# Attention with a top-half search: weights of the second correction by halves, and several instructions in another order

**Trace summary.** One profiled execution on the slowest core, in us unless ns is written; L12 is line 12 of the kernel. 1 busy time (PEld: TensorE's weight loads), 2 busy tenths in 40 slices (PEclk: granted clock), 3 DMA queues, 4 the chain that ended last, 5 costly groups with the idle time before them and its releaser, 6 DMA issues.

```text
span 1352.6 us, 21992 instructions
## 1 busy us (share of the span) xinstructions
PE 933.3 (69%) x6024; PEld 556.6 (41%) x6024; DVE 1134.2 (84%) x3239; ACT 1098.4 (81%) x1661; POOL 751.4 (56%) x2111
## 2 busy tenths in 40 slices
PE   5852277777777777777777777726677777659897
PEld 4630133334433444333333334413333333336676
DVE  3756989999999999999999999979999999968123
ACT  2328899999999999999999999958999999963410
POOL 3005756666666666666666666655666666670102
PEclk9965556555555555666666666656666666667898
DMA  4730111011111111111111111101111111300000
GB/s 135 219 125 12 16 17 17 17 17 17 18 17 17 17 18 17 17 18 17 17 17 17 17 15 14 16 8 17 17 18 17 17 17 18 64 18 9 7 1 16
DMA packets 74152, 37.42 MB, mean 28 GB/s; under 512 B 44668, under 2 KB 67344, under 8 KB 74008
## 3 DMA queue, kind: packets, MB, share of 16 engines
q1 hardware_dynamic: 74008, 35.84, 13.9%
HBM read 27.95 MB, written 7.87 MB: 26 GB/s over the span
## 4 chain that ended last, share of the span: by engine, by line
ACT 26%; issue 20%; POOLq 20%; POOL 13%; PE 10%; DVE 8%; DVEq 1%; SPq 1%; DMA 0%; ACTq 0%
ACT signs L727 20%; POOLq L532 5%; ACT arena L738 5%; POOLq L547 4%; POOL trial L569 4%; PE ps L982 3%; PE ps L1086 3%; POOL trial L541 2%; POOLq L534 2%; POOL f_u L589 2%; POOL gain L554 2%; POOLq L566 2%; POOLq L572 1%; PE ps L922 1%; POOLq L530 1%
## 5 line engine op out<-in xcount | busy, mean ns | idle before, releaser
L727 ACT ACTIVATE signs<-arena,trial 128x1601 int8<-128x1601 f32 x512 | 829.9, 1630 | 39.9 <-POOL trial L596 29.1
L964 PE MATMUL ps<-qst,kst 74*128 74x256 bf16 (+1 forms) x832 | 302.0, 374 | 191.4 <-DVE drop L1569 125.3
L967 PE MATMUL ps<-ident_b,drop 128*128 128x128 bf16 (+1 forms) x1664 | 305.7, 286 | 0.0
L1366 DVE MAX8 cand<-y 128x8 f32<-128x228 f32 (+1 forms) x896 | 279.7, 384 | 10.1
L541 POOL TENSOR_SCALAR trial<-sgn,nunit,base 128x1 f32<-128x1 f32 x128 | 90.4, 718 | 299.5 <-ACT signs L727 299.5
L1542 DVE TENSOR_SCALAR_CACHE_REDUCE arena<-ps,shift 128x1601 f32<-128x1601 f32 x128 | 240.1, 1876 | 19.9 <-PE ps L1014 13.3
L738 ACT ACTIVATE arena<-ps 128x512 f32<-128x512 f32 (+1 forms) x448 | 220.2, 561 | 41.5 <-PE ps L967 41.3
L1014 PE MATMUL ps<-kst,qst 72*128 72x512 bf16 (+1 forms) x512 | 192.8, 529 | 88.5 <-DVE arena L1542 85.1
L1360 DVE SCALAR_TENSOR_TENSOR y<-arena,trial 128x1601 f32<-128x1601 f32 x128 | 241.2, 1884 | 10.4 <-ACT signs L727 8.1
L967 PEld LDWEIGHTS ps<-ident_b,drop 128*128 128x128 bf16 (+1 forms) x1664 | 223.2, 134 | 39.9
L982 PE MATMUL ps<-arena,V_all 128*9 128x256 f32 (+1 forms) x1664 | 211.0, 603 | 31.2 <-ACT heads_q L753 27.6
(11 more groups left out here) (188 smaller groups left out, 1150.4 us busy)
## 6 DMA issues: line engine op xcount, KB each, us to landing
kst<-k_parts SPq DMA_DIRECT2D x192, 75.0 KB
k_parts<-arena SPq DMA_DIRECT2D x12, 400.2 KB, 4.4
arena<-in_ctxT SPq DMA_DIRECT2D x4, 800.5 KB
arena<-in_ctx SPq DMA_DIRECT2D x4, 768.0 KB
qst<-q_parts SPq DMA_DIRECT2D x192, 12.0 KB
q_parts<-arena SPq DMA_DIRECT2D x36, 64.0 KB, 1.6
qst<-tops SPq DMA_DIRECT2D x128, 0.5 KB
V_all<-in_W SPq DMA_DIRECT2D x1, 1536.0 KB
```

The lines of the kernel that those rows point to most:

```text
L727: act.activation(signs[:, k, :], S_at(g, k), ACT.Sign, bias=trial[:, col(t)], scale=-1.0, accum_out=sgn[r % 2][:, col(t)]).then_inc(s_cnt[ ...
L964: pe.matmul(ps_x(x)[0:m, q:q + L], kst[0:3 * PART + 2, n % HR, c * P:c * P + m], qst[0:3 * PART + 2, n % HR, :], start=True, stop=False)
L967: mm = pe.matmul(ps_x(x)[0:m, q + t * P:q + t * P + P], drop[h * QT + t][:, c * P:c * P + m], ident_b[:], start=False, stop=(t == QT - 1))
L1366: dve.max(cand[:, k, 8 * i:8 * i + 8], y[k % 2][:, i * SEG:e])
```

**Timings so far.**

| What | Before |
|---|---|
| Time, median of three (range) | 1351.95 us (1351.92 to 1352.85) |
| Time of the profiled execution, its span | 1354.38 us, 1352.6 us |
| VectorE busy | 1134.2 us (84%) |
| ScalarE busy | 1098.4 us (81%) |
| TensorE busy (matmul) | 933.3 us (69%) |
| GpSimd busy | 751.4 us (56%) |
| One steady stage (last rounds of counting at 1129.52 and 1163.82 us) | 34.3 us |
| Chain that ended last: ScalarE, "issue", GpSimd's queue, GpSimd, TensorE, VectorE | 26, 20, 20, 13, 10, 8% |

**Reference program.**

```python
Q, K, V = heads(layernorm(x) @ Wq.T + bq), heads(ctx @ Wk.T + bk), heads(ctx @ Wv.T + bv)
scores = Q @ K.T / sqrt(8)                      # (4, 16, 256, 1601)
top, idx = top_k(scores, 800)
attn = zeros_like(scores).at[idx].set(softmax(top))
x = x + merge(attn @ V) @ Wo.T + bo
h = layernorm(x)
e = argmax(softmax(h @ Wr.T))                   # one expert of 8 for each token
y = gelu(h @ W1[e] + b1[e]) @ Wf + bf + h
out = x + (y - mean(y)) * rsqrt(var(y) + 1e-12) * gamma + beta
```

**Patch.** The weights of the second correction are computed for two tiles at a time instead of four. The first half's stand between the two halves of the first correction, the second half's between the two halves of the second correction. On ScalarE the copy of the second half's parts comes after four counting passes instead of two, and the copy of its heads after the first three exponentials. On TensorE the marks come ahead of the values' product, and the sum of the parts after the first three groups of masked scores. The output bias is added by a matmul of one row into the projection, and no longer by GpSimd to x. In the last stage, norms, transposes and the masks of the last stage stand elsewhere in their engines' orders.

```diff
--- before.py
+++ after.py
@@ -132,7 +132,8 @@
         wo = sb("wo", [P, D])
         wr = sb("wr", [P, NE])
         bqc, bkc = sb("bqc", [P, 1]), sb("bkc", [P, 1])
-        bob = sb("bob", [P, D])
+        bob = sb("bob", [1, D])
+        row1 = sb("row1", [1, P])
         eps5, eps12 = sb("eps5", [P, 1]), sb("eps12", [P, 1])
 
         ps = es.enter_context(nc.psum_tensor("ps", [P, 8, 512], F32))
@@ -297,7 +298,6 @@
         s_wf = sem("s_wf")
         s_epk = sem("s_epk")
         s_epb = sem("s_epb")
-        s_exb = sem("s_exb")
         s_hn = sem("s_hn")
         s_hb = sem("s_hb")
         s_hc = sem("s_hc")
@@ -431,7 +431,7 @@
             inputs(1)
             for dst, src in ((ranks, ranks_in), (firsts, firsts_in), (adds, adds_in), (wo, WoT), (wr, WrT)):
                 sp.dma_start(dst[:, :], src).then_inc(s_const, 16)
-            sp.dma_start(bob[:], bo.rearrange("(a d) -> a d", a=1).broadcast_to([P, D])).then_inc(s_const, 16)
+            sp.dma_start(bob[:], bo.rearrange("(a d) -> a d", a=1)).then_inc(s_const, 16)
             for b in range(B):
                 rows = slice(b * H * PART, (b + 1) * H * PART)
                 if b >= 2:
@@ -500,6 +500,7 @@
             for i in range(2):
                 pool.memset(cx[i][:, :, D:D + 1], 1.0)
             pool.memset(ones[:], 1.0)
+            pool.memset(row1[:], 1.0)
             pool.memset(eps5[:], 1e-5)
             pool.memset(eps12[:], 1e-12)
             pool.memset(c_one4[:], 1.0)
@@ -522,15 +523,16 @@
                 pool.drain()
                 pool.tensor_tensor(top_hl[:, :, 1], top_w[:], top_hl[:, :, 0], ALU.subtract).then_inc(s_tw, 1)
 
-            def weigh(f, stiff):
-
-                pool.tensor_tensor(i_off[:], f, f, ALU.mult)
-                pool.drain()
-                pool.tensor_scalar(i_off[:], i_off[:], stiff, None, ALU.add)
-                pool.drain()
-                pool.tensor_tensor(i_off[:], i_off[:], c_neg[:], ALU.pow)
-                pool.drain()
-                pool.tensor_tensor(w_off[:], f, i_off[:], ALU.mult)
+            def weigh(f, k, stiff):
+
+                i = i_off[:, k]
+                pool.tensor_tensor(i, f, f, ALU.mult)
+                pool.drain()
+                pool.tensor_scalar(i, i, stiff, None, ALU.add)
+                pool.drain()
+                pool.tensor_tensor(i, i, c_neg[:, k], ALU.pow)
+                pool.drain()
+                pool.tensor_tensor(w_off[:, k], f, i, ALU.mult)
                 pool.drain()
 
             def first_step(g, h):
@@ -541,11 +543,12 @@
                     pool.tensor_scalar(trial[:, col(t)], sgn[0][:, col(t)], nunit[:, col(t)], base[:, col(t)],
                                        ALU.mult, ALU.add).then_inc(s_thr[1], 1)
 
-            def after_first(g):
-
-                pool.tensor_scalar(f_off[:], sgn[0][:, col(g * G, G)], -1.0, AIMED, ALU.mult, ALU.add)
-                pool.drain()
-                weigh(f_off[:], STIFF0)
+            def after_first(g, h):
+
+                c, k = col(g * G + h * QT, QT), col(h * QT, QT)
+                pool.tensor_scalar(f_off[:, k], sgn[0][:, c], -1.0, AIMED, ALU.mult, ALU.add)
+                pool.drain()
+                weigh(f_off[:, k], k, STIFF0)
 
             def gains(f, h):
 
@@ -574,7 +577,7 @@
             def after_second(g):
 
                 pool.tensor_tensor(goal[:], trial[:, col(g * G, G)], unit[:, col(g * G, G)], ALU.add)
-                weigh(f_at[:], STIFF1)
+                weigh(f_at[:], slice(0, G), STIFF1)
 
             def third_step(g, h):
 
@@ -643,9 +646,10 @@
             for s in range(1, NG):
                 g = s - 1
                 first_step(g, 0)
+                after_first(g, 0)
                 first_step(g, 1)
-                after_first(g)
                 second_step(g, 0)
+                after_first(g, 1)
                 second_step(g, 1)
                 after_second(g)
                 third_step(g, 0)
@@ -656,17 +660,14 @@
 
             g = NG - 1
             first_step(g, 0)
+            after_first(g, 0)
             first_step(g, 1)
-            after_first(g)
             second_step(g, 0)
+            after_first(g, 1)
             second_step(g, 1)
             after_second(g)
             pool.wait_ge(s_ex, 16 * B)
             pool.memset(c_half, -0.5)
-            for h in range(B):
-                pool.tensor_tensor(xb[h].rearrange("p (n d) -> p n d", n=QT),
-                                   xb[h].rearrange("p (n d) -> p n d", n=QT),
-                                   bob[:].unsqueeze(1).broadcast_to([P, QT, D]), ALU.add).then_inc(s_exb, 1)
             third_step(g, 0)
             pool.wait_ge(s_st1, B - 1)
             deviation(0, B - 1, 1e-5, s_sd1)
@@ -781,15 +782,15 @@
 
             for s in range(1, NG):
                 counts(s - 1, 0, 0)
+                counts(s - 1, 0, 1)
                 if s >= 4:
                     copy_parts(s - 4, 1)
-                counts(s - 1, 0, 1)
                 counts(s - 1, 1, 0)
-                if s >= 4:
-                    heads_out(s - 4, 1)
                 counts(s - 1, 1, 1)
                 if s >= 3:
                     exps(s - 3, 0, 3)
+                if s >= 4:
+                    heads_out(s - 4, 1)
                 counts(s - 1, 2, 0)
                 if s >= 3:
                     exps(s - 3, 3, 6)
@@ -807,21 +808,21 @@
 
             g = NG - 1
             counts(g, 0, 0)
+            counts(g, 0, 1)
             copy_parts(g - 3, 1)
-            counts(g, 0, 1)
             counts(g, 1, 0)
-            heads_out(g - 3, 1)
             counts(g, 1, 1)
             exps(g - 2, 0, 3)
+            heads_out(g - 3, 1)
             for b in range(B - 1):
                 heads_back(b)
             counts(g, 2, 0)
             exps(g - 2, 3, 6)
             counts(g, 2, 1)
             exps(g - 2, 6, 9)
+            counts(g, 3, 0)
             for b in range(B - 1):
                 normed_T(b)
-            counts(g, 3, 0)
             exps(g - 2, 9, 12)
             copy_parts(g - 2, 0)
             counts(g, 3, 1)
@@ -1027,8 +1028,10 @@
             def project(h):
                 pe.wait_ge(s_hc, h + 1)
                 for t in range(QT):
-                    mm = pe.matmul(ps_chain(h)[:, t * P:t * P + P], ecnT[h][:, t * P:t * P + P], wo[:],
-                                   start=True, stop=True)
+                    pe.matmul(ps_chain(h)[:, t * P:t * P + P], ecnT[h][:, t * P:t * P + P], wo[:],
+                              start=True, stop=False)
+                    mm = pe.matmul(ps_chain(h)[:, t * P:t * P + P], row1[:], bob[:],
+                                   start=False, stop=True)
                 mm.then_inc(s_wo, 1)
 
             def normed_T(h):
@@ -1117,12 +1120,14 @@
             scores(0, 0)
 
             for s in range(NG):
+                if s >= 3:
+                    marks(s - 3)
                 if s >= 4:
                     values_of(s - 4, 1)
+                if s >= 3:
+                    exps(s - 3, 0, 3)
+                if s >= 4:
                     add_parts(s - 4, 1)
-                if s >= 3:
-                    marks(s - 3)
-                    exps(s - 3, 0, 3)
                 scores(s, 1)
                 if s >= 3:
                     exps(s - 3, 3, 6)
@@ -1139,10 +1144,10 @@
                     scores(s + 1, 0)
 
             g = NG - 1
+            marks(g - 2)
             values_of(g - 3, 1)
+            exps(g - 2, 0, 3)
             add_parts(g - 3, 1)
-            marks(g - 2)
-            exps(g - 2, 0, 3)
             for b in range(B - 1):
                 heads_back(b)
             exps(g - 2, 3, 6)
@@ -1175,12 +1180,12 @@
             exps(g - 1, 9, 12)
             add_parts(g - 1, 0)
             exps(g - 1, 12, 14)
+            marks(g)
             up_pair(0, 3)
             values_of(g - 1, 1)
             mask(1, 0)
             add_parts(g - 1, 1)
 
-            marks(g)
             bias(1)
             up_pair(1, 0)
             exps(g, 0, 9)
@@ -1472,7 +1477,7 @@
                 return ins
 
             def residual(h):
-                dve.wait_ge(s_exb, h + 1)
+                dve.wait_ge(s_ex, 16 * B)
                 dve.wait_ge(s_wo, h + 1)
                 dve.tensor_tensor(x1[h], ps_chain(h), xb[h], ALU.add)
                 dve.drain()
@@ -1615,9 +1620,9 @@
             for b in range(B - 1):
                 residual(b)
             candidates(3)
-            order(g - 1)
             for b in range(B - 1):
                 norm(b)
+            order(g - 1)
 
             select(g, 0)
             for b in range(B - 1):
@@ -1640,11 +1645,11 @@
             tokens(0, 3)
             order(g)
 
-            tokens(1, 0)
             fetch(g)
             verify(g)
             for k in range(G):
                 mask(g, k)
+            tokens(1, 0)
             tokens(1, 1)
             tokens(1, 2)
             tokens(1, 3)
```

**Predicted.** ScalarE was taken as nearly full in a 34.3 us stage, with GpSimd keeping up as what decides. Gains of 0.2 us in each of 27 stages (5 us) and 5 us at the end gave 1342 us, range 1320 to 1362.

**Effect.** The edit hardly moved the run time (+0.36%).

The change made the kernel slower: 1356.64 us, the median of nine runs, against 1351.92 us before, also nine; the ratio is 1.0036 (95% interval 1.0021 to 1.0050). The profiled execution has a span of 1355.5 us, against 1352.6 us before.

The account below looks back on a forecast made before the run.

Parts of the forecast that it names:

- the orders remove ScalarE's wait for the heads' parts and VectorE's for the marks: Steady stage: reordering removes waits of about 0.4 us for parts (ScalarE) and 0.7 us for marks (VectorE).
- GpSimd then decides: Steady stage: ScalarE reaches the last round some 0.4 us earlier, so whether GpSimd keeps up decides.
- one half moves into GpSimd's idle time: GpSimd, steady stage: one half's weights fill idle time; the second correction can start about 3 us earlier, at 718.5.
- the forecast 2.3: GpSimd's weights: 2.3 us per half, since most of these small instructions cost the same for two columns.
- a wait of ScalarE of 0.9 us a stage: Steady stage: VectorE stalls GpSimd up to 2 us, leaving about 0.9 us wait against 1.15 us of both before.
- The gain of 5 us at the end: Last stage: bias additions leave GpSimd, norms ahead of ordering no longer hold the last counting round; 5 us counted.
- where I said, before the choice of the experts: Last stage: VectorE still has the same work before the experts' choice, so 5 us counted, not the whole gap.
- The way to the other side that I named: Steady stages: VectorE's masks fall into the second correction, GpSimd 2 us later, each stage 0.8 us longer: 1368 us; slower 0.26.

Follow-up runs that it names:

- the end alone: Kernel before with bias by one-row matmul, norms ahead of ordering, copies of transposes behind first last-round counts; tokens and last masks unmoved: 1348.19 us, ratio 0.9967.

**Why the prediction was wrong.**

The main cause of the slowdown is the halving itself: it doubles the small GpSimd instructions that make the weights, and GpSimd's chain from the first to the third correction is what ScalarE waits for. With the weights put back to whole and everything else of the change kept, the kernel took 1333.98 us, 18.0 us below the 1351.95 us of before; with the halves it takes 1356.64 us. So the orders and the end gained 18.0 us and the halves cost 22.7 us; with the end alone the kernel took 3.8 us less than before. Put alone into the kernel before, the halves cost 45.0 us (1396.93 us).

- **That the orders remove ScalarE's wait for the heads' parts and VectorE's for the marks was right.** ScalarE's wait for the parts went from 4.1 us to nothing between 660 and 1060 us, VectorE's for the marks from 7.8 to 2.0 us. That GpSimd then decides was right as well: ScalarE's waits for it went from 8.0 to 13.6 us in that stretch, and to 1.9 us with whole weights.
- **That one half moves into GpSimd's idle time, so that the second correction starts about 3 us earlier and pays for the half left behind, is the step that failed.** In the mean of 23 steady stages the second correction started 10.75 us after the stage's first pass, against 13.14 us before, and 11.55 us with whole weights in the new orders. So the orders alone give 1.6 us, and the moved half only 0.8 us. The half left behind makes the way from there to the third trial 2.4 us longer (14.2 against 11.8 us), so that the third trial comes 1.6 us later than with whole weights (24.9 against 23.3 us after the first pass). I read the idle time from the trace before, where GpSimd waited some 3.4 us between the halves of the first correction. But the early marks bring VectorE's masks forward by 3 us, to 4.1 us after the stage's first pass, and these and the product before them hold GpSimd up in just that time. In one stage after the change the first correction's two instructions took 2.89 us instead of 0.66, the first half's weights 3.5 us (649.42 to 652.91) instead of the forecast 2.3. They then delayed the second half's first trial, a wait of 3.4 us between 660 and 1060 us that the forecast put at nothing. But the filled idle time is not the whole of it: with the halves alone in the kernel before, the idle time was free and the second correction did start 2.4 us earlier, yet the third trial came 1.5 us later, because the way between them grew by 3.9 us.
- **The second half's weights between the two second corrections were counted at 2.3 us and took 3.8 us** (656.42 to 660.19), of which 1.5 us are one addition stretched from 0.23 to 1.70 us by a product of VectorE; without it the 2.3 us hold, and a stall of 1.4 us by the same product stands in the stage with whole weights too. I allowed for such a stall, in a wait of ScalarE of 0.9 us a stage against 1.15 us for both waits before. The wait for the third correction came out near that, 10.2 us in 10 waits; with the new wait for the first correction the sum was 13.6 us against 12.1 us over the same 400 us, an increase where I forecast a fall. That new wait is not a loss that could be had back: with the first half's weights behind both first corrections it is gone, and the kernel took 1363.52 us.
- **The gain of 5 us at the end was about right for the end alone, and missing in the change.** With the end alone, the kernel before took 1348.19 us against 1351.95 us, 3.8 us less. After the change ScalarE's counting ended 6.3 us earlier, and most of it was lost where I said, before the choice of the experts. In the trace nothing was left at the end: from the third correction of the thirty-first stage on it took 189.2 us, against 189.1 us before. It had gained 2.9 us by 1294 us and lost them behind it, 1.2 us to the matmuls of the bias and 1.7 us to a pair of up-projections while 0.83 of the clock was granted against 1.00 before; whether the change caused the latter is open.
- **The way to the other side that I named, masks falling into GpSimd's second correction at 0.8 us a stage, is close to what happened**, but they fell into the first correction, and a steady stage grew by 0.2 us (34.2 to 34.4 us), because the orders paid for most of what the halves cost: with whole weights it takes 33.8 us. With the halves alone in the kernel before, the second correction did come under the second pair of masks (in one stage its two instructions at 707.18 us took 2.04 us, under masks from 707.07 to 709.10, against 0.50 us before), and a stage took 35.7 us.

Where the half stands matters little: with the second half's weights ahead of the second correction the kernel took 1360.92 us, with the first half's weights behind the first correction 1363.52 us. The place ahead that the change chose is worth 6.9 us, against the 29.5 us that halves cost when that place is not used (1363.52 less 1333.98).

How much of the 22.7 us is instructions and how much is stall was not separated by a run. The traces speak for the instructions: the way from the second correction to the third trial is 2.4 us longer than with whole weights, the second half's instructions alone take 2.3 us, and the stall of some 1.5 us by VectorE's product stands in both.

**What to carry to other kernels.**

Splitting work on GpSimd into halves is not free when its instructions are a few columns wide: the half costs nearly what the whole does (here 2.3 us against about 2.6 us, stalls taken off). So such a split pays only if what the moved part brings forward is more than what the part that stays adds; here it was 0.8 against 2.4 us. An idle time read from a trace holds for the orders of that trace; a change that also lets another engine run earlier can fill it, so ask which of VectorE's instructions will then lie there. And a change of several parts whose sum is near zero should be run part by part: here two parts of 18 and 23 us hid each other.

**What the runs showed of the hardware.**

In these traces VectorE's products with two tensors of SBUF, and its masks from SBUF to SBUF, held a small GpSimd instruction that began after them until they ended. One addition of a constant in the weights (L531, between 250 and 900 us, after the change) took 0.24 us at most in the 41 cases that no such VectorE instruction overlapped, and 1.71 us in the mean of the 15 that one did, a product each time, and it ended 0.09 us after the product; in the kernel before, none of 38 was overlapped and none took over 0.24 us. With whole weights, in the same stretch, the addition ended 0.07 to 0.08 us after the mask in the eight cases where a mask had begun before it, and took 0.23 us in the three where the mask began some 0.1 us after it. The Trainium skill's "GPSIMD Engine Reference", under "Specifications", says that GpSimd's interfaces to SBUF are shared with VectorE, with contention when VectorE's instruction runs in a 2-port performance mode or has two inputs in SBUF. This trace agrees for the products, which have two such inputs, and shows the size: the whole remaining time of the VectorE instruction is lost. Which mode the masks run in, no run here shows.

The cost of such an instruction hardly depended on its width. Undisturbed, the multiplication by the error took 0.20 us for two columns and for four, and the addition 0.23 and 0.24 us; only the power differed, 0.72 us for two columns and 1.04 us for four.
